# A float32 convolution as split f16 products: the fine half of each row set by an accumulating DMA

### What does this kernel compute?

```python
# x: (32, 256, 64, 64) f32; weight: (256, 256, 3, 3) f32
def reference(x, weight):
    g = x.reshape(32, 32, 8, 64, 64)                 # GroupNorm, 32 groups, eps 1e-5
    m, s = g.mean((2, 3, 4), keepdims=True), g.var((2, 3, 4), keepdims=True)
    return x + conv3x3(((g - m) / sqrt(s + 1e-5)).reshape(x.shape), weight)   # padding 1
```

### Which lines change?

`low_part` is gone. ScalarE's `high_part` writes the row set twice: its negative, rounded to f16, into `v_lo`, and then the f16 value into `v_hi`. GpSimd, which did nothing in the loop, waits for that and issues a DMA that adds the f32 row set `vrow` onto `v_lo`; its landing is what TensorE waits for, and what frees the row buffer. `vrow` has two buffers now, and to make room the third weight row `w_row2` uses `first` during the start, so ScalarE waits for the weights before the first image.

```diff
@@ -56,13 +56,12 @@
         xn = sb("xn", [P, HALF + 4, CH, W], f32)
 
         diff = sb("diff", [P, TILES, 4, CH, W], f32)
-        vrow = sb("vrow", [P, TILES, 2, CH, W], f32)
+        vrow = sb("vrow", [P, 2, TILES, 2, CH, W], f32)
         v_hi = sb("v_hi", [P, 3, TILES, 2, CH, W], f16)
         v_lo = sb("v_lo", [P, 3, TILES, 2, CH, W], f16)
         u_hi = sb("u_hi", [P, 6, UCOL], f16)
         u_lo = sb("u_lo", [P, 6, UCOL], f16)
         w_row0 = sb("w_row0", [P, UCOL], f32)
-        w_row2 = sb("w_row2", [P, UCOL], f32)
         first = sb("first", [P, CH, 2, NPIX], f32)
         sumdiff = sb("sumdiff", [P, CH, TILES, 2, W], f32)
         junk = sb("junk", [P, 2, PIECE], f16)
@@ -82,7 +81,7 @@
 
 
         wT = [w_row0[:, :], sumdiff[:, :, :, :, :].rearrange("p c t b w -> p (c t b w)")[:, 0:UCOL],
-              w_row2[:, :]]
+              first[:, :, :, :].rearrange("p c b n -> p (c b n)")[:, 0:UCOL]]
         wbuf = xbuf[:, 1].rearrange("p h c n -> p (h c n)")
         wraw = wbuf[:, 0:CH * C * 9].rearrange("p (c n) -> p c n", c=CH)
         mix = [wbuf[:, n * UCOL:(n + 1) * UCOL] for n in range(4)]
@@ -120,7 +119,7 @@
         diff_ready = sem("diff_ready")
         vrow_ready = sem("vrow_ready")
         v_hi_ready = sem("v_hi_ready")
-        v_ready = sem("v_ready")
+        lo_added = [sem(f"lo_added{k}") for k in range(3)]
         products_done = sem("products_done")
         first_ready = sem("first_ready")
         set_read = sem("set_read")
@@ -194,6 +193,16 @@
                                pattern=[[GROUP, P // GROUP], [0, GROUP]],
                                channel_multiplier=-1).then_inc(const_ready, 1)
 
+            def add_fine(g, k, b):
+
+                wait_all(pool, (v_hi_ready, g + 1))
+                pool.dma_start(v_lo[:, k].rearrange("p t j c w -> p (t j c w)"),
+                               vrow[:, b].rearrange("p t j c w -> p (t j c w)"),
+                               accum_op=ALU.add).then_inc(lo_added[k], 16)
+
+            for g in range(6 * IMAGES):
+                add_fine(g, g % 3, g % 2)
+
 
         @block.scalar
         def _(act):
@@ -239,11 +248,13 @@
                                                    scale=gain[:, c:c + 1])
                 ins.then_inc(norm_ready, 1)
 
-            def high_part(g, k):
+            def high_part(g, k, b):
 
                 wait_all(act, (vrow_ready, g + 1), (products_done, 2 * g - 4))
-                nc.scalar.activation(v_hi[:, k].rearrange("p t j c w -> p (t j c w)"),
-                                     vrow[:, :, :, :, :].rearrange("p t j c w -> p (t j c w)"),
+                fine = vrow[:, b].rearrange("p t j c w -> p (t j c w)")
+                nc.scalar.activation(v_lo[:, k].rearrange("p t j c w -> p (t j c w)"), fine, ACT.Copy,
+                                     scale=-1.0)
+                nc.scalar.activation(v_hi[:, k].rearrange("p t j c w -> p (t j c w)"), fine,
                                      ACT.Copy).then_inc(v_hi_ready, 1)
 
             def copy_first(u, k, c):
@@ -274,7 +285,7 @@
                         square_up(i + 1, 1 - par, 1)
                     copy_first(u, k, 1)
                     if not (last and s >= 4):
-                        high_part(g + 2, (k + 2) % 3)
+                        high_part(g + 2, (k + 2) % 3, s % 2)
                     if s == 0:
                         normalise(i, par, 1)
                     if not last:
@@ -298,12 +309,13 @@
             root_up(0)
             normalise(0, 0, 0)
             high_weights(1, 2, mix[2], -1.0 / 6)
-            high_part(0, 0)
+            high_part(0, 0, 0)
             high_weights(2, 3, mix[0], 1.0 / 24)
             high_weights(3, 4, mix[3], 1.0 / 24)
-            high_part(1, 1)
+            high_part(1, 1, 1)
             high_weights(4, 0, wT[0], 0.25)
             high_weights(5, 5, wT[2], 1.0)
+            act.wait_ge(u_ready, 6)
             image(0, 0)
             with act.Fori(0, IMAGES // 2 - 1) as two:
                 image(2 * two + 1, 1)
@@ -319,7 +331,7 @@
                 if wait_weights:
                     pe.wait_ge(u_ready, 2 * (k + 1))
 
-                wait_all(pe, (v_ready, 6 * i + s + 1 if c == 0 else 0), (set_read, q - SETS + 1))
+                wait_all(pe, (lo_added[k], 16 * (2 * i + s // 3 + 1) if c == 0 else 0), (set_read, q - SETS + 1))
                 for b, j in enumerate(PAIRS[k]):
                     bank = prod[:, q_set(k, c), b, :].rearrange("p (t w) -> p t w", w=W)
                     n = 0
@@ -413,7 +425,7 @@
                 nc.vector.tensor_tensor(shift[:, :], negmean[:, :], gain[:, :],
                                         ALU.mult).then_inc(gain_ready, 1)
 
-            def transform(u, k):
+            def transform(u, k, b):
 
                 flat = xn[:, :, :, :].rearrange("p r c w -> p (r c w)")
                 R = CH * W
@@ -426,16 +438,18 @@
                     return diff[:, :, a:a + n, :, :].rearrange("p t r c w -> p t (r c w)")
 
                 def vset(a, n):
-                    return vrow[:, :, a:a + n, :, :].rearrange("p t j c w -> p t (j c w)")
+                    return vrow[:, b, :, a:a + n, :, :].rearrange("p t j c w -> p t (j c w)")
 
                 g = 3 * u + k
+
+                freed = (lo_added[(k + 1) % 3], 16 * (u + 1 if k == 2 else u))
                 if k == 0:
 
                     wait_all(dve, (norm_ready, u + 1), (vrow_ready, g))
 
                     nc.vector.scalar_tensor_tensor(dif(0, 2), rows(1, 2), -4.0, rows(3, 2), ALU.mult,
                                                    ALU.add).then_inc(pq_ready, 1)
-                    wait_all(dve, (pq_ready, u + 1), (v_ready, g))
+                    wait_all(dve, (pq_ready, u + 1), freed)
                     nc.vector.tensor_tensor(vset(0, 1), dif(1, 1), dif(0, 1), ALU.add)
                     nc.vector.tensor_tensor(vset(1, 1), dif(1, 1), dif(0, 1),
                                             ALU.subtract).then_inc(vrow_ready, 1)
@@ -445,23 +459,17 @@
                         diff[:, :, :, :, :].rearrange("p t r c w -> p (t r c w)"),
                         flat[:, 2 * R:(HALF + 2) * R], flat[:, 0:HALF * R],
                         ALU.subtract).then_inc(diff_ready, 1)
-                    wait_all(dve, (diff_ready, u + 1), (v_ready, g))
+                    wait_all(dve, (diff_ready, u + 1), freed)
 
                     nc.vector.scalar_tensor_tensor(vset(0, 1), dif(1, 1), 2.0, dif(2, 1), ALU.mult,
                                                    ALU.add)
                     nc.vector.scalar_tensor_tensor(vset(1, 1), dif(1, 1), -2.0, dif(2, 1), ALU.mult,
                                                    ALU.add).then_inc(vrow_ready, 1)
                 if k == 2:
-                    dve.wait_ge(v_ready, g)
+                    wait_all(dve, freed)
 
                     nc.vector.scalar_tensor_tensor(vset(0, 2), dif(0, 2), -4.0, dif(2, 2), ALU.mult,
                                                    ALU.add).then_inc(vrow_ready, 1)
-
-            def low_part(g, k):
-                dve.wait_ge(v_hi_ready, g + 1)
-                hi, lo = (v[:, k].rearrange("p t j c w -> p (t j c w)") for v in (v_hi, v_lo))
-                nc.vector.tensor_tensor(lo, vrow[:, :, :, :, :].rearrange("p t j c w -> p (t j c w)"),
-                                        hi, ALU.subtract).then_inc(v_ready, 1)
 
             def gather(u, par, h, k, c):
@@ -505,12 +513,10 @@
                     gather(u, par, h, k, 0)
                     ahead = not (last and s >= 4)
                     if ahead:
-                        transform(2 * i + (s + 2) // 3, (k + 2) % 3)
+                        transform(2 * i + (s + 2) // 3, (k + 2) % 3, s % 2)
                     gather(u, par, h, k, 1)
                     if s == 3 and not last:
                         variance(i + 1)
-                    if ahead:
-                        low_part(g + 2, (k + 2) % 3)
                     if s == 3 and not last:
                         make_gain(i + 1)
@@ -563,13 +569,11 @@
             make_gain(0)
             dve.wait_ge(mixed, 5)
             nc.vector.scalar_tensor_tensor(mix[3], w1, -2.0, mix[3], ALU.mult, ALU.add).then_inc(mixed, 1)
-            transform(0, 0)
+            transform(0, 0, 0)
             low_weights(1, 2, mix[2], -1.0 / 6)
-            low_part(0, 0)
-            transform(0, 1)
+            transform(0, 1, 1)
             low_weights(2, 3, mix[0], 1.0 / 24)
             low_weights(3, 4, mix[3], 1.0 / 24)
-            low_part(1, 1)
             low_weights(4, 0, w0, 0.25)
             low_weights(5, 5, w2, 1.0)
             image(0, 0)
```

### What does the profiler show before the change?

One profiled execution on the slowest core, in us unless ns is written; L12 is line 12 of the kernel. 1 busy time (PEld: TensorE's weight loads), 2 busy tenths in 40 slices (PEclk: granted clock), 3 DMA queues, 4 the chain that ended last, 5 costly groups with the idle time before them and its releaser, 6 DMA issues.

```text
span 3054.3 us, 35859 instructions
## 1 busy us (share of the span) xinstructions
PE 3005.8 (98%) x13988; PEld 1374.1 (45%) x13988; DVE 2475.6 (81%) x2081; ACT 1394.3 (46%) x1160; POOL 1.7 (0%) x10
## 2 busy tenths in 40 slices
PE   4999999999999999999999999999999999999999
PEld 2444444444444444444444444444444444444444
DVE  8878878788887788787888877887878878778876
ACT  5454444544444544445444445444454444554441
POOL 0000000000000000000000000000000000000000
PEclk7999999999999999999999999999999999999999
DMA  3122122122121221222222212212122122122111
GB/s 139 71 97 110 69 96 99 65 110 100 65 110 69 96 110 69 96 84 80 110 84 80 110 64 101 110 64 101 74 91 110 73 92 108 57 110 108 57 55 55
DMA packets 37168, 271.02 MB, mean 89 GB/s; under 512 B 4128, under 2 KB 4128, under 8 KB 4128
## 3 DMA queue, kind: packets, MB, share of 16 engines
q1 hardware_dynamic: 37152, 270.81, 23.0%
HBM read 136.58 MB, written 134.22 MB: 89 GB/s over the span
## 4 chain that ended last, share of the span: by engine, by line
PE 98%; DVE 1%; ACT 1%; DMA 0%; issue 0%; DVEq 0%; SPq 0%
PE prod L333 98%; ACT junk L212 0%; DMA xbuf<-in_L_conv_weight_dram 0%; ACT xn L234 0%; PE stat L342 0%; PE stat L347 0%; DVE xbuf L536 0%; DVE wmax L521 0%; DVE w_row L549 0%; PE prod L369 0%; DVE v_lo L463 0%; DVE diff L436 0%; ACT v_hi L245 0%; DVE sumdiff L549 0%; DVE u_lo L541 0%; DVE xbuf L553 0%
## 5 line engine op out<-in xcount | busy, mean ns | idle before, releaser
L333 PE MATMUL prod<-v_hi,u_hi 128*128 128x504 f16 (+1 forms) x4608 | 1750.4, 380 | 17.7 <-DVE v_lo L463 17.7
L333 PE MATMUL prod<-v_hi,u_lo 128*128 128x504 f16 (+1 forms) x4608 | 1750.4, 380 | 0.0
L333 PE MATMUL prod<-v_lo,u_hi 128*128 128x504 f16 (+1 forms) x4608 | 1750.4, 380 | 0.0
L333 PEld LDWEIGHTS prod<-v_hi,u_hi 128*128 128x128 f16 x4608 | 456.3, 99 | 555.8 <-issue 18.9
L245 ACT ACTIVATE v_hi<-vrow 128x2048 f16<-128x2048 f32 x192 | 366.3, 1908 | 735.7 <-DVE vrow L452 536.5
L333 PEld LDWEIGHTS prod<-v_hi,u_lo 128*128 128x128 f16 x4608 | 451.1, 98 | 545.6 <-issue 1.4
L333 PEld LDWEIGHTS prod<-v_lo,u_hi 128*128 128x128 f16 x4608 | 451.1, 98 | 538.0 <-issue 1.1
L480 DVE SCALAR_TENSOR_TENSOR sumdiff<-prod,unsc,first 128x512 f32<-128x512 f32 x256 | 191.7, 749 | 492.1 <-ACT first L260 276.3
L463 DVE TENSOR_TENSOR v_lo<-vrow,v_hi 128x2048 f16<-128x2048 f32 x192 | 439.1, 2287 | 41.7 <-ACT v_hi L245 41.7
L258 ACT ACTIVATE first<-prod,unsc 128x512 f32<-128x512 f32 x256 | 174.7, 682 | 645.8 <-PE prod L333 645.8
L487 DVE TENSOR_TENSOR xbuf<-xbuf,sumdiff 128x2048 f32<-128x2048 f32 x128 | 293.3, 2292 | 4.4
(11 more groups left out here) (56 smaller groups left out, 629.3 us busy)
## 6 DMA issues: line engine op xcount, KB each, us to landing
xbuf<-in_x_dram SPq DMA_DIRECT2D x128, 1024.0 KB, 6.4
out_dram<-xbuf SPq DMA_DIRECT2D x128, 1024.0 KB, 3.9
xbuf<-in_L_conv_weight_dram SPq DMA_DIRECT2D x2, 1152.0 KB, 6.3
```

Source lines behind the costliest of these rows:

```text
L333: ins = nc.tensor.matmul(bank[:, :, o0:o1], u[:, j, col:col + P], v[:, k, :, b, ci, o0 + kw - 1:o1 + kw - 1], start=(n == 0), stop=(n == 3 ...
```

### How long did it take before?

| | before |
|---|---|
| time, median | 3055.8 us |
| span of the profiled execution | 3054.3 us |
| TensorE (PE) busy | 3005.8 us, 98% |
| VectorE (DVE) busy | 2475.6 us, 81% |
| ScalarE (ACT) busy | 1394.3 us, 46% |
| GpSimd (POOL) busy | 1.7 us |
| VectorE's subtractions for `v_lo` (L463), 192 | 439.1 us, 2.29 us each |
| load of 1 MB, issue to landing | 6.4 us |
| DMA queue of SyncE | 270.81 MB, 23.0% of 16 engines' span |

### Faster or slower?

The kernel now needs 1.2% more time.

With the change the kernel takes 3093.9 us (median of 4 runs, 3089.4 to 3096.2) against 3056.0 us before: ratio 1.0122, 95% interval 1.0108 to 1.0136. It is slower by 38 us.

A forecast was written before the change was run, and what follows sets the result against it. TensorE was taken to bound the kernel. The 3055.8 us before, plus 7.6 at the start and 37 for one set late in each of 31 images, gave 3100 us, range 3062 to 3270.

The forecast's parts named there:

- What bounds the kernel: Whole run: TensorE bounds it, busy 98% of the span; removing 439.1 us of VectorE subtractions can't shorten the run.
- The freed VectorE time: Steady state: without the subtraction of the step before, the gain and so the normalisation come about 1.9 us earlier.
- the 6.8 us: Next image's first set: time from the transfer's issue at 1543.9 to the set's use at about 1550.7.
- The start: First row set: the transfer lands at about 57, where the subtraction ended at 49.4; 7.6 us later, once.
- At 8 us it is 1.2 us late, once in each of 31 images: Next image's first set: an 8 us transfer with 6.8 us available lands 1.2 us late in each image, 37 us in all.
- the steady part: Loop after the start: one set 1.2 us late in each of 31 images, 37 us of the sum.
- The other sets have 9 us and more: Sets other than each next image's first: their transfers have at least 9 us, against an estimated 8 us landing.
- The other side: Transfer lands in about 4 us, coarse half early in every image: 3055.8 + 3.5 us, within 0.2%; chance 9%.

### Why was the prediction nearly right in its number and partly wrong in its reason?

The prediction was 3100 us, between 3062 and 3270; the measurement was 3093.9. The main cause of the measured loss: in each image one accumulating DMA, that of the row set made in the last step (step 5), runs beside two 1 MB loads on the same 16 DMA engines, lands in about 11.2 us in place of 5.7 to 5.9, and TensorE waits for it. TensorE's 31 waits in the loop, 29 of them for this set, cost about 32 us, and the later start costs 5.8. With only the loads of the image's second half held until it had landed, its landing fell to 5.7 us and the kernel took 3066.1 us, against 3093.9 with the change and 3056 before.

- **What bounds the kernel, and that the 439 us of VectorE subtractions buy nothing by themselves: right.** VectorE's busy time fell from 2475.6 to 2054.0 us, and even where nearly every landing came in time (3066.1 us with the loads held) the kernel was no faster than before.
- **The freed VectorE time brings the gain and the normalisation earlier, and that is needed: right, and it weighs more than the sum said.** The prediction counted it in the 6.8 us that it gave the transfer of the next image's first set (made in step 4); this was issued 6.5 us ahead of its use. With VectorE filled again by 2.3 us a step, the kernel took 3280.6 us in one run: two sets of each image were late, and TensorE's granted clock fell besides.
- **The start, predicted as 7.6 us later: right in kind, too large.** The first product began 5.8 us later (55.35 against 49.59). The term that was off is the landing: estimated at 8 us, it is 5.7 to 5.9 us where nothing else runs on the DMA engines. That the second source costs something on top of a plain transfer holds: the same DMA as a mere cast landed in 4.1 us, near the store's 3.9, and the addition is worth 1.6 us. What the software queue adds of its own was not separated.
- **"At 8 us it is 1.2 us late, once in each of 31 images", 37 us: the size and the count are met by luck, the set is another.** The set of step 4, of which this was said, landed in 5.9 us and 0.6 us early. What was late is the set of step 5, by 1.0 us where it was read, in 29 of the 31 waits; all 31 cost about 32 us. With the measured 5.9 us in the prediction's own sum the steady part would be nothing and the time, as an estimate, about 3061 us.
- **The step that failed is "The other sets have 9 us and more", taken to mean that they are in time.** It is true of the time they have: step 5's set has 10.3 us. But it took one landing time for all six transfers of an image. Two of them, those of steps 2 and 5, are issued just when a half image has been stored and the next is loaded, and take about 11 us (10.7 and 11.2 in the image that was read). The trace of before had what was needed to see it. ScalarE finishes the same set there at 1557.7, and two loads are issued from 1557.97 on:

```profile
1555.79 1.91 ACT L245 ACTIVATE v_hi<-vrow 128x2048 f16<-128x2048 f32 x1 [12.05 <-DVE vrow L452]
```

```profile
1557.97 4.56 SPq L146 DMA_DIRECT2D xbuf<-in_x_dram  x2
```

A mean DMA share of 23% over the span does not show such a place. That all queues share one set of engines is also what the Trainium skill says (page "DMA: Bandwidth & Descriptors", section "Issuing engines are not separate DMA queues"): DMAs from different engines run on the same 16 DMA engines and interleave. The runs agree: 11.2 us with the loads beside it, 5.7 without.

- **It is not the second ScalarE pass that is one too many.** Issued 1.9 us earlier, before ScalarE makes v_hi, the accumulations gave 3094.5 us: no gain. The issue then falls together with the first load's, and the landing stays some 13 us behind it.
- **The other side, a landing of about 4 us, within 0.2%: borne out.** With the addition left out of the DMA, so that it only casts (4.1 us, and 9.7 us beside the loads), the kernel took 3060.2 us in one run, 0.13% above the 3056.3 us of the kernel before measured beside it.

Left open: in one image a set of step 4 is late by over 2 us, with the change and with the loads held alike. GpSimd issues it 1.0 us after ScalarE is done, where 0.3 us is usual, and it runs beside a store and lands in 8.1 us. Why the issue is late no run shows. Nor was an issue tried that comes several us ahead of the loads, or one with the loads held only in part.

### What carries over to other kernels?

A transfer that takes over work on a tight path must be costed at the place in the timeline where it is issued: look which other transfers the same step starts, and take the landing beside them, not the one alone. Where it collides, move the transfer that has time (here the loads: held back, they delayed nothing that counts) rather than issue the urgent one a little earlier. Time freed on an engine off the critical path was worth nothing here by itself; once the change lengthened the chain through that engine, it was part of the sum.

### What did the runs show of the hardware?

- An accumulating DMA from GpSimd of 128x2048 f32 onto f16 in SBUF landed in 5.7 us alone, a casting one in 4.1 us. GpSimd was busy 0.85 us for the issue of the first and 0.53 us for that of the second. The Trainium skill has a fit for DMAs from GpSimd (page "DMA: Bandwidth & Descriptors", section "Anatomy of one DMA — SWDGE (gpsimd) path": 2.0 us and the bytes at 436 GB/s). By it an estimate for the 1 MB read is 4.4 us; the cast is near that, the accumulation 1.3 us over it.
- While an accumulation ran alone, the 16 DMA engines were busy for 0.99 of the time at 131 GB/s. Its queue took 24.7% of a span of 3093.1 us for 192 transfers, so about 4.0 us of all 16 engines each; the cast took 16.8% of 3058.4 us, about 2.7 us each.
- Beside two 1 MB loads the accumulation of step 5's set took 10.6 to 11.9 us, and 12.6 to 13.9 us when it was issued with the first of them. Where both were read, it landed 0.9 us ahead of the second load.
- TensorE's granted clock stayed at 1.00, its upper level of 2.4 GHz, after a wait of 0.85 us. After one of 4.15 us it fell to 0.50, its lower level of 1.2 GHz, for some 3.4 us. After a wait of 2.19 us it fell so in the kernel after, and after one of 2.26 us with the loads held it did not. Over the run with waits of 2.7 to 4.3 us in each image TensorE's busy time was 61.0 us longer for the same 13988 matmuls.
